# Attention statistics one tile ahead, in pairs of 64-column matmuls, with the query weights loaded first

### Which function is being tuned?

```python
# per batch entry: x is [4096, 1024]
xn  = rmsnorm(layernorm(x)) * norm_weight
q, k, v = split(xn @ w_qkv.T)                 # 8 heads of 16
q, k = l2norm over tokens(q), (k);  q = q * exp(temperature)
sim = q @ k.T                                  # 16x16 per head: tokens are summed over
x   = x + (softmax(sim) @ v).T @ w_out.T
y   = layernorm(x)
Q, K = y @ W_Q.T, y @ W_K.T;  invQ, invK = Q @ W_inv.T, K @ W_inv.T
fwd = branch(Q, K, V_fwd, W_fwd, U_fwd);  inv = branch(invQ, invK, W_inv_exp, V_inv, U_inv)
# branch: (Q V) * cumsum over tokens(K W), times softmax of a gelu router, times U, over n
x   = x + (fwd + alpha * inv) @ W_O.T
```

### What was edited?

- The query weights (`wqf`) come before x, in two halves; ScalarE does half of their scaling by gamma.
- The statistics of a tile are made one tile before its projection. Mean and mean square are 64-column matmuls in pairs, into the two halves of one PSUM bank; VectorE makes the last quarter of each tile's squares. The scale is computed on 64 partitions and written to both halves by two exponentials.
- One weight piece passes between x tiles from tile 2 on (`BETWEEN`). GpSimd's casts of R1T and WQ no longer stand behind the last projection; the load of `woutb` stands behind them.
- Fold M comes before vF, and the first feed-forward group waits for less.

```diff
-FOLD = {"UO": 0, "hF": 16, "vF": 32, "M": 40, "hI": 56, ...
+FOLD = {"UO": 0, "hF": 16, "M": 32, "vF": 48, "hI": 56, ...
+BETWEEN = [None, None, ("U", 0), ("U", 1), ("U", 2), ("U", 3), ("WOT", 0), ("WOT", 1)]
...
         def a_stats(t):
-            b0 = 2 * (t % 2)
+            b = t % 2
             if t >= 2:
                 e.wait_ge(S["a_var"], t - 1)
             for c in range(NCH):
                 if c % 4 == 0:
+                    e.wait_ge(S["a_sq"], 2 * t + c // 4 + 1)
                     cast("x", t, c // 4)
-                i = e.matmul(bank[b0], negid, rch(x16[t % 3], c), start=(c == 0), stop=(c == NCH - 1))
-            i.then_inc(S["a_negm"], 1)
-            for c in range(NCH):
-                if c % 4 == 0:
-                    e.wait_ge(S["a_sq"], 2 * t + c // 4 + 1)
-                i = e.matmul(bank[b0 + 1], invd, rch(xsq, c), start=(c == 0), stop=(c == NCH - 1))
+                if c == 6:
+                    e.wait_ge(S["a_sqv"], t + 1)
+                e.matmul(bank[b][0:64, :], negid[:, 0:64], rch(x16[t % 3], c), start=(c == 0),
+                         stop=(c == NCH - 1), tile_position=(0, 0))
+                i = e.matmul(bank[b][64:128, :], invd[:, 0:64], rch(xsq, c), start=(c == 0),
+                             stop=(c == NCH - 1), tile_position=(0, 64))
             i.then_inc(S["a_msq"], 1)
...
-        a_stats(0)
-        e.wait_ge(S["wq_g"], NCH)
         for c in range(NCH):
-            i = e.matmul(bank[4][:, 0:384], invd, wqc[:, c * 384:(c + 1) * 384], start=(c == 0),
+            e.wait_ge(S["wq_gv" if c < 4 else "wq_ga"], c % 4 + 1)
+            i = e.matmul(bank[7][:, 0:384], invd, wqc[:, c * 384:(c + 1) * 384], start=(c == 0),
                          stop=(c == NCH - 1))
         i.then_inc(S["wq_mean"], 1)
-        a_stats(1)
...
+        a_stats(0)
         for t in range(NT):
             a_qkv(t)
             if t >= 1:
                 a_gram(t - 1)
-            if t + 2 < NT:
-                a_stats(t + 2)
+            if t + 1 < NT:
+                a_stats(t + 1)
...
+        def a_sq_tail(t):                       # VectorE
+            e.wait_ge(S["st_cast"], PIECE[("x", t, 1)] + 1)
+            if t >= 1:
+                e.wait_ge(S["a_msq"], t)
+            part = slice(6 * TILE, NCH * TILE)
+            e.tensor_mul(xsq[:, part], x16[t % 3][:, part], x16[t % 3][:, part]).then_inc(S["a_sqv"], 1)
...
-            e.activation(ssb[t % 2], m2b, AF.Exp, scale=-0.5).then_inc(S["a_s"], 1)
+            for rows in (slice(64, 128), slice(0, 64)):
+                e.activation(ssb[t % 2][rows, :], m2b[64:128, :], AF.Exp, scale=-0.5).then_inc(S["a_s"], 1)
...
         for t in range(NT):                     # ScalarE
             if t + 1 < NT:
                 a_mean_square(t + 1)
+                a_scale(t + 1)
             if t + 2 < NT:
                 a_sq(t + 2)
-            if t + 1 < NT:
-                a_scale(t + 1)
             a_norms(t)
...
-        for t in range(3, 7):                   # GpSimd
+        weight_cast(Ub, "U", 0)
+        for t in range(3, NT):
             x_cast(t)
-            weight_cast(Ub, "U", t - 3)
-        x_cast(7)
-        for q in range(4):
+            name, q = BETWEEN[t]
+            weight_cast(Ub if name == "U" else WOTb, name, q)
+        for q in range(2, 4):
             weight_cast(WOTb, "WOT", q)
-        e.wait_ge(S["a_qkv"], 3 * NT)
-        load(woutb, "woutT", "ld_wout")
         for q in range(2):
             weight_cast(R1Tb, "R1T", q)
         e.wait_ge(S["wq_c"], NCH)
...
         for q in range(2, 4):
             weight_cast(R1Tb, "R1T", q)
+        e.wait_ge(S["a_qkv"], 3 * NT)
+        load(woutb, "woutT", "ld_wout")
         e.wait_ge(S["t_bO"], 1)
+        load(WINTb, "WINT", "ld_WINT")
         load(Vfb, "Vf", "ld_Vf")
-        load(WINTb, "WINT", "ld_WINT")
```

More of the change, by code:

```diff
@@ L98, in _host_prep @@
     return xs, w
-FOLD = {"UO": 0, "hF": 16, "vF": 32, "M": 40, "hI": 56, "vI": 72, "C": 80, "BF": 88, "BI": 96, "end": 104}
+FOLD = {"UO": 0, "hF": 16, "M": 32, "vF": 48, "hI": 56, "vI": 72, "C": 80, "BF": 88, "BI": 96, "end": 104}
+BETWEEN = [None, None, ("U", 0), ("U", 1), ("U", 2), ("U", 3), ("WOT", 0), ("WOT", 1)]
 def _pieces():
@@ L109, in _pieces @@
         order += [("x", t, 0), ("x", t, 1)]
-        if 3 <= t < 7:
-            order.append(("U", t - 3))
-    order += [("WOT", q) for q in range(4)]
+        order += [p for p in (BETWEEN[t],) if p]
+    order += [("WOT", q) for q in range(2, 4)]
     order += [("R1T", q) for q in range(2)]
@@ L289, in build_program @@
     names = (
-        "ld_wqkv", "ld_gamma", "ld_temp", "ld_mask", "ld_identf", "ld_r1b", "ld_r2b", "ld_eb",
+        "ld_wqkv0", "ld_wqkv1", "ld_gamma", "ld_temp", "ld_mask", "ld_identf", "ld_r1b", "ld_r2b", "ld_eb",
         "ld_alpha", "ld_alpha16", "ld_nvinv", "ld_identb", "ld_wout", "ld_R2", "ld_sel", "ld_Esel", "ld_bT",
@@ L293, in build_program @@
         "ld_WK", "ld_Wf", "st_in0", "st_in1", "st_in2", "st_in3", "st_in4", "st_in5", "st_cast", "y_in0", "y_in1", "y_in2", "out_st",
-        "consts", "wq_g", "wq_mean", "wq_c", "a_negm", "a_msq", "a_sq", "a_m2", "a_var", "a_ln", "a_s",
+        "consts", "wq_gv", "wq_ga", "wq_mean", "wq_c", "a_msq", "a_sq", "a_sqv", "a_m2", "a_var", "a_ln", "a_s",
         "a_qkv", "a_ev", "a_tr", "a_trs", "a_gram", "a_nsq",
@@ L334, in a_qkv @@
                 for c in range(NCH):
+                    if g == 0:
+                        e.wait_ge(S["wq_c"], c + 1)
                     i = e.matmul(bank[4 + g % 2], wqc[:, c * 384 + oc * 128:c * 384 + (oc + 1) * 128],
@@ L358, in tensor_program @@
         e.wait_ge(S["consts"], 1)
-        a_stats(0)
-        e.wait_ge(S["wq_g"], NCH)
         for c in range(NCH):
-            i = e.matmul(bank[4][:, 0:384], invd, wqc[:, c * 384:(c + 1) * 384], start=(c == 0),
+            e.wait_ge(S["wq_gv" if c < 4 else "wq_ga"], c % 4 + 1)
+            i = e.matmul(bank[7][:, 0:384], invd, wqc[:, c * 384:(c + 1) * 384], start=(c == 0),
                          stop=(c == NCH - 1))
         i.then_inc(S["wq_mean"], 1)
-        a_stats(1)
-        e.wait_ge(S["wq_c"], NCH)
-        e.wait_ge(S["ld_identb"], 16)
+        a_stats(0)
         for t in range(NT):
@@ L371, in tensor_program @@
                 a_gram(t - 1)
-            if t + 2 < NT:
-                a_stats(t + 2)
+            if t + 1 < NT:
+                a_stats(t + 1)
+            if t == 0:
+                e.wait_ge(S["ld_identb"], 16)
             a_transpose(t)
@@ L440, in tensor_program @@
         fold_wide("hF", 14, 16, WQb, R1Tb)
-        e.wait_ge(S["ld_Vf"], 16)
-        fold_narrow("vF", WQb, Vfb)
         e.wait_ge(S["ld_WINT"], 16)
-        fold_wide("M", 0, 8, WINTb, WQb)
+        fold_wide("M", 0, 16, WINTb, WQb)
         e.wait_ge(S["cast"], NCH)
@@ L448, in tensor_program @@
         column_sums(7, invd, ysq0, S["msq"])
-        fold_wide("M", 8, 16, WINTb, WQb)
-        e.wait_ge(S["fold_a"], FOLD["hI"] // 2)
-        e.wait_ge(S["fold_v"], FOLD["hI"] // 2)
+        e.wait_ge(S["ld_Vf"], 16)
+        fold_narrow("vF", WQb, Vfb)
+        e.wait_ge(S["fold_a"], FOLD["vF"] // 2)
+        e.wait_ge(S["fold_v"], FOLD["vF"] // 2)
         fold_wide("hI", 0, 16, Mb, R1Tb)
@@ L555, in tensor_program @@
         e.wait_ge(S["ld_Esel"], 16)
-        e.wait_ge(S["fold_a"], FOLD["end"] // 2)
-        e.wait_ge(S["fold_v"], FOLD["end"] // 2)
         for s in range(NT):
@@ L561, in tensor_program @@
             for jc in range(NCH):
+                if s == 0 and jc < 2:
+                    e.wait_ge(S["fold_a" if jc == 0 else "fold_v"], FOLD["end"] // 2 - 1)
                 h_group(s, 0, jc)
+                if s == 0 and jc == 1:
+                    e.wait_ge(S["fold_a"], FOLD["end"] // 2)
+                    e.wait_ge(S["fold_v"], FOLD["end"] // 2)
                 if jc == 4:
@@ L606, in vector_program @@
         i.then_inc(S["consts"], 1)
-        e.wait_ge(S["ld_wqkv"], 16)
         e.wait_ge(S["ld_gamma"], 16)
-        for c in range(NCH):
+        e.wait_ge(S["ld_wqkv0"], 16)
+        for c in range(4):
             e.tensor_scalar_mul(rch(wqc, c, 384), rch(wqf, c, 384),
-                                gammaS[:, c:c + 1]).then_inc(S["wq_g"], 1)
+                                gammaS[:, c:c + 1]).then_inc(S["wq_gv"], 1)
+        e.wait_ge(S["ld_wqkv1"], 16)
         e.wait_ge(S["wq_mean"], 1)
@@ L614, in vector_program @@
             e.scalar_tensor_tensor(rch(wqc, c, 384), rch(wqf, c, 384), gammaS[:, c:c + 1],
-                                   bank[4][:, 0:384], ALU.mult,
+                                   bank[7][:, 0:384], ALU.mult,
                                    ALU.subtract).then_inc(S["wq_c"], 1)
@@ L622, in a_var @@
                 e.wait_ge(S["a_ln"], t)
-            e.tensor_sub(varb, bank[2 * (t % 2) + 1], m2b).then_inc(S["a_var"], 1)
+            e.tensor_sub(varb[64:128, :], bank[t % 2][64:128, :], m2b[64:128, :]).then_inc(S["a_var"], 1)
```

(53 more changed lines are left out.)

### What did one profiled run look like?

One profiled execution on the slowest core, in us unless ns is written; L12 is line 12 of the kernel. 1 busy time (PEld: TensorE's weight loads), 2 busy tenths in 40 slices (PEclk: granted clock), 3 DMA queues, 4 the chain that ended last, 5 costly groups with the idle time before them and its releaser, 6 DMA issues.

```text
span 919.6 us, 12631 instructions; the slowest of 8 cores (912.0 to 919.6 us)
## 1 busy us (share of the span) xinstructions
PE 885.1 (96%) x4345; PEld 393.0 (43%) x4345; DVE 431.1 (47%) x628; ACT 261.7 (28%) x396; POOL 272.8 (30%) x223
## 2 busy tenths in 40 slices
PE   3799899999999999999999999999999999999998
PEld 1344434444444444444444444444444444444433
DVE  1333633223321456726646654673664665451372
ACT  2577321331111531430521332133052142222100
POOL 2556510000000470453443246045244324500000
PEclk9799999999999999999999999999999999999998
DMA  8999928225443000021013013003001201101102
GB/s 256 302 343 339 320 97 128 56 46 92 92 110 120 1 1 1 24 109 53 1 69 115 1 46 138 1 24 125 36 1 69 114 2 48 45 1 46 46 0 92
DMA packets 13885, 80.72 MB, mean 88 GB/s; under 512 B 2816, under 2 KB 3456, under 8 KB 7680
## 3 DMA queue, kind: packets, MB, share of 16 engines
q1 hardware_dynamic: 12096, 68.87, 20.8%
q0 software_dynamic: 1728, 11.04, 7.1%
HBM read 74.17 MB, written 16.78 MB: 99 GB/s over the span
## 4 chain that ended last, share of the span: by engine, by line
PE 94%; DVE 3%; DMA 2%; issue 1%; ACT 1%; SPq 0%; DVEq 0%; ACTq 0%
PE pb L512 24%; PE pb L476 24%; PE pb L381 19%; PE pb L535 13%; PE pb L335 5%; DMA wqf<-wqkvT 2%; PE pb L326 2%; PE pb L492 1%; PE pb L486 1%; PE pb L321 1%; DVE rqk L660 1%; PE pb L542 1%; PE pb L527 1%; PE pb L520 0%; DVE wqc L614 0%
## 5 line engine op out<-in xcount | busy, mean ns | idle before, releaser
L956 ACT ACTIVATE hsb<-pb,r1bS 128x512 bf16<-128x512 f32 x128 | 87.8, 687 | 217.6 <-PE pb L476 217.5
L535 PE MATMUL pb<-P,UO 128*128 128x512 bf16 x512 | 123.1, 386 | 0.0
L476 PE MATMUL pb<-yn,AhF 128*128 128x512 bf16 x512 | 120.3, 379 | 1.4 <-DVE R1Tb L655 1.1
L512 PE MATMUL pb<-yn,R1Tb 128*128 128x512 bf16 x512 | 120.9, 379 | 0.2 <-DVE P L754 0.2
L512 PE MATMUL pb<-yn,AvFI 128*128 128x512 bf16 x512 | 121.0, 379 | 0.0
L476 PE MATMUL pb<-yn,AhI 128*128 128x512 bf16 x512 | 120.5, 379 | 0.0
L804 DVE TENSOR_TENSOR ybuf<-ybuf,pb 128x512 f32<-128x512 f32 x64 | 43.9, 685 | 139.2 <-PE pb L535 139.2
L737 DVE TENSOR_TENSOR_SCAN cumS<-onesCol,carry,pb 128x512 f32<-128x512 f32 x56 | 71.7, 1280 | 58.0 <-PE pb L512 58.0
L1111 POOL TENSOR_TENSOR yn<-ybuf,accM 128x512 bf16<-128x512 f32 x56 | 68.9, 1272 | 79.4 <-ACT accM L975 73.1
L1115 POOL TENSOR_TENSOR yn<-yn,ssb 128x512 bf16<-128x512 bf16 x56 | 63.0, 1162 | 45.5 <-ACT ssb L943 45.5
L476 PEld LDWEIGHTS pb<-yn,AhI 128*128 128x128 bf16 x512 | 49.9, 98 | 60.4 <-issue 0.5
(11 more groups left out here) (178 smaller groups left out, 918.7 us busy)
## 6 DMA issues: line engine op xcount, KB each, us to landing
ybuf<-xT SPq DMA_DIRECT2D x8, 2048.0 KB, 8.2
outT<-ybuf SPq DMA_DIRECT2D x32, 512.0 KB, 2.6
AvFI<-xT SPq DMA_DIRECT2D x8, 1024.0 KB, 13.8
AhF<-xT SPq DMA_DIRECT2D x4, 1024.0 KB, 18.0
AhI<-xT SPq DMA_DIRECT2D x4, 1024.0 KB, 21.1
AvFI<-R1T SPq DMA_DIRECT2D x4, 1024.0 KB, 12.4
AhF<-U SPq DMA_DIRECT2D x2, 1024.0 KB, 16.3
AhI<-U SPq DMA_DIRECT2D x2, 1024.0 KB, 18.6
```

The source lines that it names most:

```text
L476: i = e.matmul(bank[n % 2], w[:, c * D + jc * 128:c * D + (jc + 1) * 128], rch(yn[s % 2], c), start=(c == 0), stop=(c == NCH - 1))
L512: i = e.matmul(bank[k], w[:, c * KR + (kc % 4) * 128:c * KR + (kc % 4 + 1) * 128], rch(yn[s % 2], c), start=(c == 0), stop=(c == NCH - 1))
L535: i = e.matmul(bank[k], UO[:, kc * D + dc * 128:kc * D + (dc + 1) * 128], rch(P2, kc), start=False, stop=(kc == NCH - 1))
L956: e.activation(hsb[n % 6], bank[n % 2], AF.Gelu, bias=r1bS[:, k % 8:k % 8 + 1]).then_inc(S["gelu"], 1)
```

### What were the times without the change?

| what | value |
|---|---|
| time, median of 3 runs (lowest) | 923.56 us (921.84) |
| the profiled execution: its time, its span | 921.1 us, 919.6 us |
| TensorE busy, share of the span | 885.1 us, 96% |
| first projection on the chain of waits | 34.46 us |
| last projection: start, and of the first fold behind it | 96.70 us, 104.24 us |
| GpSimd's cast of one 1 MB piece | 1.89 us |
| ScalarE's square of half a tile (128x2048) | 1.91 us |
| DMA rate in the first five slices of 23.0 us | 256, 302, 343, 339, 320 GB/s |
| longest single waits of TensorE in the folds and at their end | 4.2 us (UO), 1.0 us (Mb), 1.1 us (R1Tb, whose memory holds the last fold) |

### What happened to the run time?

The kernel now needs 1.5% less time.

The changed kernel takes 0.9854 of the time of the one before (95% interval 0.9821 to 0.9886). Two executions took 908.75 and 906.17 us, 907.5 on average (two more, in which the cores of a die ran at a lower granted clock, are left out). That is some 13.5 us less (0.0146 of 922); 903 was predicted, with a range of 895 to 911.

A forecast was written before the change was run, and what follows sets the result against it. The prediction took TensorE and the DMA engines to bound the attention stage, with loads becoming the limit. Attention stage 13 us, stall 5.5 and folds 1.8 summed to 20 us saved: 903 us, range 895 to 911.

The forecast's parts named there:

- the largest term: Attention stage: paired statistics and earlier projections leave loads as the limit; folds start near 91 us instead of 104.24, 13 us.
- The stall: First folds: casts no longer pile up until the last projection, so VectorE's maximum and TensorE wait less; about 5.5 us.
- The reordered folds: Folds behind the attention stage: the new order saves most of two waits of 1.0 and 1.1 us, about 1.8.
- The step that failed: Attention stage: 23.6 MB land by 77.6 us, then some 11 us of work and a tail of 2 before the folds.
- The way to a slower time: Attention stage: TensorE, idle between tiles, at half clock throughout; 15.2 us a tile, end near 957 us; chance of slower 0.03.

### Why the time fell into the range and the largest term was wrong

**What made the kernel faster.** About half of the 13.5 us is a stall that went. In the kernel before, GpSimd cast the later weights only after the last projection, and then five to seven pieces without a gap. Meanwhile a 128x2 maximum on VectorE took 7.0 to 10.7 us, the read-outs of the fold results waited behind it, and the UO folds took 30.3 to 34.5 us, by core. After the change the maximum takes 0.50 us (slowest core) and the folds 28.0 to 28.1. With these casts freed of their wait for the last projection, and nothing else changed in the kernel before but the place of the `woutb` load behind them, the time fell to 0.9926 of it (0.9901 to 0.9952), 6.8 us. The attention stage gave 5.2 us in the median of the cores (4.2 on the slowest), and the stretch with the reordered folds 2.4: the waits of 1.0 and 1.1 us at Mb and at the last fold are gone from the trace (this part was not tried alone).

The Trainium skill bears on the stall: the page SBUF — State Buffer, section "Who interferes with whom", says that a VectorE operation with two inputs in SBUF contends with a GpSimd operation that reads SBUF, and that for one in a two-port mode whoever issues first has the shared port pair for the whole instruction, while the other is blocked fully. The trace after agrees for two inputs: VectorE's 128x1024 product took 0.69 us alone and 1.99 beside a cast, ending 0.55 us behind the cast's end. Whether the maximum, which has one input, ran in a two-port mode no run shows.

**The forecast and the range.** The forecast added a stage 13 us shorter, a stall of 5.5 us and 1.8 us from the folds: 20 us, of which 13.5 came. The time lies in the range because the range reached 8 us above the forecast; that it covered a miss of 8 us in the largest term is luck, since the prediction names no such miss.

**The stall, forecast 5.5 us: right, with a reservation about its cause.** The forecast gave the reordered casts as the reason. That is enough by itself, as the 6.8 us show. It is not needed: with the wait put back into the changed kernel the time stayed at 908.05 us. There only two to four casts pile up, because the projections end earlier relative to the loads, and the maximum got in behind the second. On two cores it did so with no gap between the casts, and why is open.

**The reordered folds, forecast 1.8 us: right in size.** 2.4 us were measured, for the stretch as a whole.

**The attention stage, forecast 13 us: wrong.** It gave 5.2 (4.2 on the slowest core). The pairs did what was forecast, 1.75 us for both statistics, and the projections began 12 us sooner (22.27 us against 34.26 on the slowest cores). But from there a tile took 9.5 to 10.0 us by core, where it had taken 9.3. The step that failed took the loads as the only limit: tile 7 should have landed at 77.6 us, and 13.4 us later the folds should have started, at 91.

On the slowest core tile 7 landed at 81.1. That is 3.5 us late, 2.1 of them because tiles came in every 9.7 us (casts from tile 3 to tile 7 ended at 44.18 and 83.08) and not every 9.2. The rates were not at fault but the 23.6 MB counted: by the rates of this kernel (257, 314, 328 and 338 GB/s in its first four stretches of 20 us) some 25 MB, an estimate, had moved by then, small loads and parts of later pieces among them. And from its landing to the first fold it took 19.0 us, not 13.4, because TensorE was not free for it: the third part of tile 6's projection began only at 87.21 and tile 7's statistics at 89.25, when its cast had ended at 83.08.

**The order on VectorE, 3.7 us.** VectorE squares a quarter of the next tile, waits for that tile's cast to do so, and only then reads out the q of the finished tile, which frees the bank for the third part of its projection. With that square moved behind the read-out, and with the loads as they were, the first fold came at 94.51 instead of 98.18 in the median, and the kernel took 904.11 us. Tile 7's last cast then started at 81.1 us and the folds 13.4 us behind it, as the prediction had it. A part of the 3.7 us is the clock, which fell once on six cores of the change as made, at a cost of 1.6 us, and not with the square moved.

**The loop that the prediction did not draw.** Loads that land sooner would not have brought 91 us either. With statistics only one tile ahead, TensorE's statistics feed ScalarE's and VectorE's scale, the scale lets VectorE read out q, the read-out frees the bank for the third part of the projection, and only then come the next statistics. The prediction compared the busy time of the engines, 7.6 us on TensorE and 8.3 on ScalarE, but this chain takes 8.95 us, in which TensorE stands still for the rest. Three runs show it. With all of x loaded ahead of the weights, the stage ran at 8.95 us a tile, not at 7.6, and the first fold came at 94.36 us. With half of the pairing undone, the statistics took 0.87 us longer and the tiles passed every 9.84. With a second buffer for the squares, four banks instead of two, and all of x ahead, they passed every 8.0 us and the first fold came at 88.32. So the late landing (81.1 us and the 13.4 behind it) and the loop each put the folds near 94.4 us, and VectorE's order made it 98.2.

**And a wall stands behind the loop.** The kernel with the loosened loop was no faster than the one in which x alone was moved ahead (903.39 against 903.79 us). On its slowest core the folds then waited 4.7 us behind the softmax mask, which stood at the end of the queue of loads and landed at 117 us; with the mask loaded early, they waited 3.2 us on the slowest core for the output weights, issued behind the last cast at 121 us. In these two kernels folds that started at 88 to 90 us gained nothing over 94. That the forecast 91 us would have met the same two loads in the change as made is argued from this and was not tried.

**The way to a slower time**, a clock at half speed throughout the stage, did not come. In small it did: the granted clock was 0.91 in the worst stretch of 20 us on the slowest core, after a single wait of 2.98 us.

What the query weights ahead of x and the statistics one tile ahead are worth was not tried alone. Half of the pairing is worth 3.1 us in the change as made.

### What carries over to other kernels?

Where a resource is freed by moving work a stage later, draw the loop of one iteration across all engines and add up its latencies; the busiest engine gives only a lower bound. On an engine that works in order, an operation that waits for the next iteration's data must not stand in front of one that frees this iteration's buffers. And before a stage is sped up, look at what its followers load last: small constants behind a train of weights take back what is won.

### What did the runs show of the hardware?

A blocked VectorE operation is not always served in turn. On one core of the kernel before, the maximum ran from 104.53 to 115.25 us while GpSimd ended six casts; on others it got in after four or five, on five of the eight cores where GpSimd waited for the next cast's data. There a gap of 0.2 us was enough. It is not always needed: on two other cores, and on two with the wait put back into the changed kernel, the maximum got in between casts that follow without a gap.

A wait of TensorE can cost more than itself. On six cores of the changed kernel the granted clock fell to its lower level (1.2 of 2.4 GHz) once in the stage, after a wait of 2.1 to 3.0 us for a read-out, and the way from that third group to the next projection took 5.97 to 6.02 us instead of 4.35 (on the five of them whose records are complete). Waits of 2.5, 2.6 and 3.0 us passed without it on other tiles and cores.

TensorE runs ahead between column groups. With eight 64-column matmuls for one half of a bank in front of eight for the other, the second eight began after 0.90 us, with three of the first still to start, and both took 2.6 us instead of the 3.45 of two passes. (The profiler models the ends of matmuls; the starts are as recorded.) The Trainium skill, page TensorE: Matmul & The Clock Gate, section "The mechanism", says that weight loads are pulled ahead but that matmuls start and end strictly in order; the records here show starts out of program order, and the measurement decides.
